# Rotary weights behind two semaphores with the rope table between them, and three moves in the order of work, in an eight-core attention and experts kernel

## The diff under test

On the queue, the rope table (288 KB) goes between the first rotary weights (wqp1, 512 KB) and the two half-width ones (wqp2, 128 KB each; 64 partitions each). The rotary weights have two semaphores instead of one, so the first products wait for wqp1 alone and the second ones for wqp2. On TensorE the first absorbed products come before the first turning of keys, and the mean product before the turning of the core's own tokens. ScalarE takes the absorbed products before the keys, and VectorE turns the first keys before it scales the second half of the latents.

```diff
@@ queue of SyncE
-            sp.dma_start(wqp1[:], wqp1_d).then_inc(ld["wqp"], 16)
+            sp.dma_start(wqp1[:], wqp1_d).then_inc(ld["wqp1"], 16)
+            sp.dma_start(rope_s[:], rope_d).then_inc(ld["rope"], 16)
             for g in range(2):
-                sp.dma_start(wqp2[QL2 * g:QL2 * (g + 1), :], wqp2_d[:, g * BANK:(g + 1) * BANK]).then_inc(ld["wqp"], 16)
-            sp.dma_start(rope_s[:], rope_d).then_inc(ld["rope"], 16)
+                sp.dma_start(wqp2[QL2 * g:QL2 * (g + 1), :], wqp2_d[:, g * BANK:(g + 1) * BANK]).then_inc(ld["wqp2"], 16)
             folding_weights(1)
@@ ScalarE
             take_a1(0)
+            absorbed(0)
             take_keys()
-            absorbed(0)
             take_a1(1)
@@ VectorE
             key_latents(0)
-            key_latents(1)
             dve.wait_ge(ld["rope"], 16)
             rotary_keys(0)
+            key_latents(1)
             rotary_keys(1)
@@ TensorE
+            pe.wait_ge(ld["win"], 16)
+            pe.wait_ge(cab_done, 1)
+            for k in range(KH):
+                mm = pe.matmul(ps[:, MEAN_BANK, 0:CIN], ca_b[:, k, :], w_in[:, k, :], start=(k == 0), stop=(k == KH - 1))
+            mm.then_inc(mean_mm, 1)
+
             pe.wait_ge(ld["ident"], 16)
             pe.wait_ge(ld["xk_q"], 16)
             for k in range(KH):
                 mm = pe.transpose(ps[:, CQT_BANK, k * P:(k + 1) * P], x_tokv[:, SQ, k * P:(k + 1) * P], ident)
             mm.then_inc(xq_mm, 1)
 
-            pe.wait_ge(ld["win"], 16)
-            pe.wait_ge(cab_done, 1)
-            for k in range(KH):
-                mm = pe.matmul(ps[:, MEAN_BANK, 0:CIN], ca_b[:, k, :], w_in[:, k, :], start=(k == 0), stop=(k == KH - 1))
-            mm.then_inc(mean_mm, 1)
@@ 
-            def products(w1, w2, banks, first, width):
+            def first_products(w1, banks, first, width):
                 for odd in range(2):
                     at = odd * BANK + first
                     pe.matmul(ps[:, banks[odd], 0:width], cq_t1[:], w1[:, at:at + width], start=True, stop=False)
+
+            def second_products(w2, banks, first, width):
                 for odd in range(2):
                     rows = slice(QL2 * odd, QL2 * (odd + 1))
                     pe.matmul(ps[:, banks[odd], 0:width], cq_t2[rows, :], w2[rows, first:first + width], start=False,
                               stop=True).then_inc(qp_mm, 1)
@@ 
-            pe.wait_ge(ld["wqp"], 48)
-            products(wqp1, wqp2, ROT_BANKS, 0, BANK)
+            pe.wait_ge(ld["wqp1"], 16)
+            first_products(wqp1, ROT_BANKS, 0, BANK)
+            pe.wait_ge(ld["wqp2"], 32)
+            second_products(wqp2, ROT_BANKS, 0, BANK)
@@ 
+            absorbed_products(0)
             turn_keys(0)
-            absorbed_products(0)
             fold_queries(1)
```

More of the change, by code:

```diff
@@ L169, in build @@
         ps = ctx.enter_context(nc.psum_tensor("ps", [P, 8, BANK], F32))
-        ld = {n: sem("ld_" + n) for n in ("small", "mod_a", "win", "ident", "mask", "rope", "kab", "wqp", "oab", "wo0", "wo1",
+        ld = {n: sem("ld_" + n) for n in ("small", "mod_a", "win", "ident", "mask", "rope", "kab", "wqp1", "wqp2", "oab", "wo0", "wo1",
                                           "mod_ga", "mod_b", "wqn0", "wqn1", "xk_q", "xk0", "xk1")}
@@ L1011, in absorbed_products @@
                     pe.wait_ge(qabs_done, 2)
-                products(a_1, a_2, ABS_BANKS[g], 4 * KVL * g, 4 * KVL)
+                first_products(a_1, ABS_BANKS[g], 4 * KVL * g, 4 * KVL)
+                second_products(a_2, ABS_BANKS[g], 4 * KVL * g, 4 * KVL)
             turn_tokens(0)
```

## The computation

```python
h = _layernorm(x) * (1 + ca) + sa                 # ca, sa from silu(c) @ wmod
q = rmsnorm(h @ wq_a.T, q_a_ln_w) @ wq_b.T        # 192 latents -> 16 heads x (128 + 64)
q_nope, q_pe = q[..., :128], q[..., 128:]
ckv = h @ wkv_a.T
kv = rmsnorm(ckv[..., :64], kv_a_ln_w)
k_pe = ckv[..., 64:]
q_pe, k_pe = apply_rope(q_pe, cos, sin), apply_rope(k_pe, cos, sin)
q_abs = einsum('bhsd,hdc->bhsc', q_nope, q_absorb)
scores = (einsum(q_abs, kv) + einsum(q_pe, k_pe)) * SCALE, causal
x = softmax(scores) @ kv, by out_absorb and wo;  x1 = x_in + ga * x
h = _layernorm(x1) * (1 + cb) + sb
out = x1 + gb * experts(h)                        # top 2 of 8, silu(h @ wi_0) * (h @ wi_1) @ wo
```

## The kernel as it stood

| what | value |
| --- | --- |
| time, median of 3 runs | 110.52 us (110.5 to 110.67) |
| the profiled execution's own time | 110.31 us |
| its span, slowest core (core 2) | 108.5 us (cores 107.1 to 108.5) |
| TensorE matmul busy | 101.9 us, 94% of the span |
| VectorE, ScalarE, GpSimd busy | 69%, 61%, 56% |
| granted TensorE clock | 1.000 on every core |
| chain that ended last, by engine | PE 64%, DMA 15%, DVE 9%, SPq 5% |
| largest part of the chain by line | DMA rope_s, 15% |
| HBM rate over the span | 143 GB/s; the DMA engines are busy up to about 53 us |

### One profiled run, no edit

The page is one execution under the profiler, slowest core; times in us unless marked ns, Lnnn a source line. Parts: engine busy times, 40 slices in busy tenths (PEclk is TensorE's granted clock), DMA queues, the critical chain, the costliest instruction groups (busy, mean ns, idle before and its releaser), DMA issues.

```text
span 108.5 us, 2465 instructions; the slowest of 8 cores (107.1 to 108.5 us)
## 1 busy us (share of the span) xinstructions
PE 101.9 (94%) x894; PEld 85.5 (79%) x894; DVE 74.8 (69%) x218; ACT 66.6 (61%) x169; POOL 60.9 (56%) x54
## 2 busy tenths in 40 slices
PE   6999999699999999999999999999899999999990
PEld 6997799427968868777898898897688777788990
DVE  0015797689787878699789979778834698534471
ACT  3107376604596768799997978989698411345430
POOL 0001035667800399977380094949799897996420
PEclk9999999999999999999999999999999999999999
DMA  2889999999999999999300000000000000000001
GB/s 24 235 219 292 312 301 269 288 356 293 305 282 343 333 300 360 335 350 319 163 29 0 0 0 6 0 3 0 0 6 0 3 0 0 6 3 0 0 0 48
DMA packets 4316, 15.69 MB, mean 145 GB/s; under 512 B 592, under 2 KB 1360, under 8 KB 4048
## 3 DMA queue, kind: packets, MB, share of 16 engines
q1 hardware_dynamic: 4016, 15.44, 45.7%
q10 hardware_dynamic: 288, 0.10, 0.6%
HBM read 15.40 MB, written 0.13 MB: 143 GB/s over the span
## 4 chain that ended last, share of the span: by engine, by line
PE 64%; DMA 15%; DVE 9%; SPq 5%; issue 2%; POOL 1%; ACT 1%; DVEq 0%; ACTq 0%
DMA rope_s<-in_rope 15%; PE ps L1099 7%; PE ps L1170 5%; PE ps L1296 5%; PE ps L1274 5%; PE ps L1164 5%; PE ps L1117 4%; PE ps L1132 4%; PE ps L1055 4%; PE ps L1142 3%; PE ps L1196 3%; PE ps L1186 2%; PE ps L1283 2%; PE ps L915 2%; DVE w_hi L716 2%
## 5 line engine op out<-in xcount | busy, mean ns | idle before, releaser
L878 POOL TENSOR_TENSOR lo_first<-w_first,w_hi 128x1536 fp32r<-128x1536 f32 x4 | 13.8, 3458 | 10.6 <-ACT w_hi L422 10.6
L800 POOL TENSOR_TENSOR rstd<-var_e,half_neg 128x4 f32<-128x4 f32 (+1 forms) x3 | 2.6, 868 | 15.0 <-DVE var_e L540 15.0
L401 ACT ACTIVATE probs<-ps,neg_use 128x128 f32<-128x128 f32 x32 | 9.1, 368 | 1.1 <-DVE neg_use L657 1.0
L928 PE MATMUL ps<-warm_mat 128*128 128x128 f32 x42 | 8.0, 369 | 1.0 <-DVE k_tok L510 1.0
L493 ACT ACTIVATE act_hi<-ps 128x256 fp32r<-128x256 f32 x8 | 3.1, 385 | 8.9 <-PE ps L1283 8.9
L928 PEld LDWEIGHTS ps<-warm_mat 128*128 128x128 f32 x42 | 7.6, 280 | 1.0 <-DVE k_tok L510 1.0
L1164 PEld LDWEIGHTS ps<-v_either,probs_t 128*128 128x128 f32 x48 | 6.3, 189 | 2.2 <-issue 1.1
L774 DVE TENSOR_TENSOR act_lo<-ps,act_hi 128x256 fp32r<-128x256 f32 x8 | 3.4, 425 | 6.2 <-ACT act_hi L493 5.8
L1164 PE MATMUL ps<-v_either,probs_t 128*128 128x130 f32 x48 | 6.9, 279 | 0.5 <-DVE q_all L672 0.4
L1170 PE MATMUL ps<-k_tok,probs_t 128*64 128x65 f32 x192 | 7.4, 226 | 0.0
L1170 PEld LDWEIGHTS ps<-k_tok,probs_t 128*64 128x64 f32 x192 | 6.2, 137 | 1.0
(11 more groups left out here) (222 smaller groups left out, 302.6 us busy)
## 6 DMA issues: line engine op xcount, KB each, us to landing
w_first<-in_w_exp SPq DMA_DIRECT2D x4, 768.0 KB, 23.2
wo<-in_wo SPq DMA_DIRECT2D x2, 1024.0 KB, 21.3
wqn<-in_wqn SPq DMA_DIRECT2D x2, 768.0 KB, 15.6
wqn<-in_w_exp SPq DMA_DIRECT2D x2, 768.0 KB, 26.8
x_tok<-in_xk SPq DMA_DIRECT2D x2, 512.0 KB, 9.2
wmod_b<-in_wmod_b SPq DMA_DIRECT2D x1, 768.0 KB, 24.0
x_t<-in_w_exp SPq DMA_DIRECT2D x1, 768.0 KB, 26.5
x_tok<-in_w_exp SPq DMA_DIRECT2D x1, 768.0 KB, 28.6
```

The lines of the kernel that those rows point to most:

```text
L401: act.activation(probs[:, p % 2, u * P:(u + 1) * P], sx(p % 2)[:, u * P:(u + 1) * P], ACT.Exp, bias=bias[:, u:u + 1]).then_inc(exp_x, 1)
L878: pool.tensor_tensor(w_parts[e][1][:, :, parts], w_exp[e][:, :, parts], w_parts[e][0][:, :, parts].bitcast(F32), ALU.subtract).then_inc(lo ...
L928: pe.matmul(ps[:, bank, 0:P], warm_mat[:], warm_mat[:], start=True, stop=True)
```

## Measured

Change in run time: +10.9%.

The changed kernel took 122.47 us (median of 4, 122.29 to 122.98), the kernel before 110.59 us beside it: ratio 1.109, 95% interval 1.105 to 1.114. It is slower by a tenth. The ratio goes by two of the four executions, in which pairs of cores on both halves of the chip had a low clock; none of the four was without such a pair. In the profiled execution four cores needed some 120 us and four needed 106.5 to 108.1 us.

What follows compares the result with a forecast made beforehand. TensorE was taken to set the pace where the change acts and, almost wholly, until 73 us; starting the work of 24.37 us at about 23.7 saves 0.65 us, giving 109.9 us, range 109.5 to 110.5.

Steps and rivals of the forecast that it cites:

- The hole between the rotary products and the first key turning closes: On TensorE between 20 and 24.4 us: waits of 1.07 us for rotary weights and 0.18 us for GpSimd's rotary keys shrink or vanish.
- The second half-width transfer lands where rope did: On the DMA queue: rope goes ahead, landing near 19.5 to 21 us, and the last rotary weights land near 22.6 us.
- The mean product's move brings nothing: At the kernel's start: the move saves at most the 0.16 us the token turning waited, swallowed by the later wqp2 wait.
- 0.65 us less in all: On TensorE after the rotary products: what started at 24.37 us starts at about 23.7 us, 0.65 us less.
- The 0.65 us should reach the end: From the key turning on: waits run almost wholly over TensorE until 73 us, so the saving carries through to 109.9 us.
- The strongest opposite case: Second half-width transfer, queued behind rope, lands at 23.5 us or later; products end at 24.6, time 110.7 us; slower 0.08.

## Review

### Why the prediction was wrong

The kernel was forecast at 109.9 us and took 122.47 us. **The main cause is the granted clock of TensorE.** About 11.5 us into the run it fell from full to 0.81 on pairs of neighbouring cores and stayed there while TensorE worked: 120.5 us for a core with the low clock and 106.5 us for one with the full clock, in the same execution of the same program. The kernel's time is that of its slowest core, so one low pair of four is enough.

The steps, one by one:

- **The hole between the rotary products and the first key turning closes.** Right. The wait of 1.07 us for the rotary weights and that of 0.18 us for the rotary keys were gone on the full-clock core that was compared, and the first key turning began at 23.96 us instead of 24.37 us with 1.7 us more of work ahead of it.
- **The second half-width transfer lands where rope did, near 22.6 us.** Too late for most cores and too early for others. In the result's profile the second products waited on no core, and on the core that was compared they began at 21.21 us. In three profiles of kernels with the rotary weights on two semaphores, four cores waited 0.84 to 1.38 us, until 23.1 to 23.5 us, and the others at most 0.53 us. They had issued these transfers latest in their executions, at 6.8 us or later, and each time the slowest core of the execution was among them, so the end gains less than the best core does.
- **The mean product's move brings nothing, as the wait for wqp2 swallows it.** Not settled. With the rest of the change in place the kernel took 109.73 us with the move and 110.20 us without it, ratios 0.992 (0.989 to 0.995) and 0.995 (0.992 to 0.998) against before: the intervals overlap. The slowest core of each of the two profiles did wait for wqp2 (1.33 and 1.38 us), as forecast. Where wqp2 is there in time nothing is left to swallow the gain. There token waits of up to 0.6 us stood ahead of the turning in kernels without the move, and on cores without any wait the stretch from the modulation products to the turning of the key tokens took 4.82 us with the move and 4.94 us without it.
- **0.65 us less in all, as work.** The mechanism was right and the size somewhat small: in the result's profile the full-clock cores took 95.5 to 95.6 us from the query latents' product to the end, against 96.4 to 96.8 us before, and on a chip where the clock never fell the changed kernel took 109.73 us beside 110.79 us, ratio 0.992, about 0.9 us. The rotary and absorbed part alone gave 0.991 and 0.995 on two chips.
- **"The 0.65 us should reach the end."** This is the step that failed. It took the work behind the change, almost all of it TensorE's, with its durations at full clock. At 0.81 the expert products took 463 ns instead of 417 ns, the first rotary products 727 ns instead of 618 ns, and the run from the query latents' product to the end 109.1 us instead of 95.5 us: 13.6 us, some fifteen times the gain.

The strongest opposite case of the prediction had been a late transfer, 110.7 us; no case had a change of clock in it.

How much of this is the change's doing? On the chip of the result the clock fell in 4 of 4 executions of the changed kernel and in none of 4 of the kernel before. On another chip the kernel before had it too, in 9 of 17 executions, but almost always on one pair of cores (8 of the 9); the changed kernel, beside it, brought it to the three other pairs in 8 of 24 cases against 1 of 51 (pairs times executions). On a further chip nothing had it, in 29 executions of four kernels. So the fall depends on the chip. The counts also say that the change makes it more frequent: the split on the chip of the result comes by chance in one case of 70, and on the other chip the further pairs point the same way, while the executions alone (6 of 8 against 9 of 17) would not show it. As for the part of the change, the fall came with the mean product's move alone (2 of 7 executions, beside 0 of 17 of the kernel before), in none of 4 with only that move taken back out of the change, and less often with a pause of 0.6 us ahead of the mean product (3 of 12, beside 6 of 8 without it). All this points to the mean product that now follows the modulation products directly. It isn't shown: by chance alone the first of these splits would come in one case of 13, the second in one of three and the last in one of 25, and the repetition landed on the chip that never fell. Nor is it plain what the move does, as on six of the eight cores of the kernel before TensorE had no gap there either, only the short turning of the core's own tokens. Two things are excluded as the sole cause: TensorE running on without a pause from the bias product into the query latents' product (with a pause of 0.6 us there 3 of 12 executions fell all the same), and VectorE's passes beside the bias product (without them 6 of 7 fell).

The Trainium skill, on the page TensorE: Matmul & The Clock Gate, Part 1, tells of a peak-current limiter that takes a die to 13/16 of the clock once three of its cores run dense matmuls, and holds it while the load lasts. The trace agrees on the level (0.81) and on its lasting to the end of the work; it differs on the unit, which here is a pair of cores: 0 and 1 were low while 2 and 3 of the same die stayed at 1.000. By that rule every execution of both kernels would have been low, near 122 us, and 48 of the 67 weren't. That the limiter looks at current, as the page has it, no run here shows.

### What to carry to other kernels

When a kernel on all eight cores keeps TensorE busy from end to end, read the granted clock of each core ahead of any wait. A reordering that closes gaps of tenths of a microsecond early in the program can be worth 0.8% and still lose a tenth, and the loss comes in some executions and on some chips only. Time such a change on more than one chip, with the kernel before beside it, and count low pairs, as a median over a handful of executions is a coin toss between 110 and 122 us. A saving shown on one core is worth what it saves on the core that ends last.

### What the runs showed of the hardware

- There is a level of the granted clock between full and half: 0.81. In the two profiled executions with it, it came just before 11 us and at about 11.6 us into the run, on both cores of a pair, and no later pause brought the clock back, the longest one seen being 0.93 us. For the executions without a profile the mean clock gives an estimate: most fell between 9.5 and 15 us, one pair (0.823) at about 7 us and one (0.868) at about 34 us, so the fall isn't tied to one instruction.
- At 0.81 the time doesn't grow by 1/0.81, which would be 23%: from the query latents' product to the end it grew by 14% (95.5 to 109.1 us), and the mean of a 512-column expert product by 11% (417 to 463 ns). Four first rotary products, from their start to the start of the next, came nearest with 21% (1.91 to 2.32 us).
- The same program shows it in 9 of 17 executions on one chip and in 0 of 17 and 0 of 11 on two others.
- Single cores with a mean clock of 0.97 to 0.985 occurred as well, in the kernel before too, and such a core took 0.9 to 4.7 us more than the slowest one at full clock (for example 112.0 us beside 106.7 to 108.7 us).
- From issue to landing the two half-width transfers took 13.0 to 14.5 us on the eight cores before (medians of each core's two) and 13.0 to 13.9 us in the result, although rope (288 KB) now stood ahead of them: what the new order added was a later issue, by 0.8 us in the mean of the cores.
